# First query and key projections in two halves of 256 tokens ahead of the values, in a transformer block on eight cores

## The chip, the cores and the metric

One Trainium2 chip, eight cores, one batch element of 512 tokens on each; the program is the same on all cores and they share nothing but the memory they load from. The metric is the device time of the slowest core in microseconds (us). The kernel before takes 336.55 us (median of three runs, 336.52 to 336.59).

## The reference

```
xn  = (x - mean) / sqrt(var + 1e-5)                 # 512 tokens x 512, no gain or bias
q,k,v = xn @ Wq.T, xn @ Wk.T, xn @ Wv.T             # 16 heads of 128; rope on q and k
attn  = softmax(causal(q @ k.T * 128**-0.5))
y     = (attn @ v) / 3 @ Wo.T
h     = silu(xn @ gate_w.T * gate_s) * (xn @ up_w.T * up_s)     # 1408 wide, ternary weights
out   = x + y + h @ down_w.T * down_s
```

All arrays are f32. The kernel keeps f32 accuracy by cutting each operand into a high part (rounded to fp32r by ScalarE) and a low part (the rest, a subtraction on VectorE or GpSimd) and taking three products: high by high, high by low, low by high.

## The kernel before, in words

The program is written by hand, one instruction list for each engine, with semaphores between them; nothing reorders it.

**Weights.** They are cut into 97 "units" of 128 x 512 (`unit_order`). SyncE loads each into one of five staging tiles (`w_stage`), `ACT` writes its high part into a place (`w_ring`), and VectorE or GpSimd (`LO_ON`, by `lo_engine`) subtracts to get the low part. SyncE may reuse a staging tile when the low part is done. Units 0 to 3 are the four contraction blocks of the values for heads 0 to 3, units 4 and 5 the query and key of head 0; units 6 and 7 the query and key of head 1. Twelve units belong to the start.

**The start.** x comes in four tiles of 128 tokens. For each tile t VectorE takes statistics (`statistics`, L888; `variance`, L892 and L894, which adds epsilon), GpSimd takes the inverse root (`root`, L804), VectorE normalises (`normalise`, L901) into one of two buffers, TensorE transposes it against an identity matrix (`transpose_x`, L425, four blocks of 128 x 128), ScalarE writes the high part of the transposed tile (`split_x`, L666), VectorE the low part (L907). TensorE meanwhile runs `warm_up` (19 products of 256 columns on zeros, L420), then the transposes of tiles 0 and 1, the values of token tile 0 and half of tile 1 (`high_values`, `low_values`, L441), the transposes of tiles 2 and 3, the rest of tile 1, the query and the key of head 0 over all 512 tokens (`project`, 12 products of 512 columns each), and the values of tiles 2 and 3. Then `scores(0)` (L481) begins the loop over heads.

**PSUM.** Eight banks: three for scores, `p_q`, `p_k`, `p_v`, `p_y`, `p_o`. The values of tiles 0 and 2 go to `p_y`, those of 1 and 3 to `p_v`; the transposes of x use the three score banks and `p_o`.

**What orders the loads.** SyncE's one queue: x tile 0, the identity (64 KB), x tile 1, units 0 to 3, x tiles 2 and 3, units 4 and 5, the cosine, sine and mask tables, and from then on a unit whenever a staging tile is free.

**The loop.** For each head: scores, the next head's query and key, transposes of the probabilities, a tile of values or of the output projection, attention times values. Then the output projection and the gated layers. L216 is the helper `products`, that issues the three products of an operand pair.

## Time and profile before

| | |
|---|---|
| runs | 336.55 us median, 336.52 to 336.59 |
| profiled execution | 336.18 us |
| its span (first to last instruction) on the slowest core | 334.0 us, core 6; the cores lie from 332.4 to 334.0 |
| TensorE busy | 324.4 us (97% of the span) |
| VectorE, ScalarE, GpSimd busy | 218.6, 210.3, 171.8 us |
| start of the first scores, core 6 | 30.39 us |

The profiled execution's time lies 2.18 us above its slowest span, and 0.37 us under the median of the runs. Times in the rows are us from a core's first instruction. Two matmuls overlap, so a group of n products shows n gaps and one tail.

### The profile page before, as it was taken

To read this page: it belongs to the slowest core of one execution; us is meant where nothing else is said; L and a number is where in the kernel's file an instruction comes from. 1 tells how busy PE (TensorE), PEld (TensorE's weight loads), DVE (VectorE), ACT (ScalarE), POOL (GpSimd) and SP (SyncE) were. 2 spreads that over 40 slices of the span, in tenths; PEclk is the share of its full clock that TensorE was granted. 3 is DMA by queue.
4 is the path that set the end of the run, shared out by engine and by line. 5 is a ranking of instruction groups with operands and counts; after the bars stand their busy time and mean duration, and the time that the engine had idled before them with its cause. 6 is when DMAs were issued, how large, how long until landed. Compare 5 with 4: busy or idle time off the path is not lost.

```text
span 334.0 us, 4824 instructions; the slowest of 8 cores (332.4 to 334.0 us)
## 1 busy us (share of the span) xinstructions
PE 324.4 (97%) x1617; PEld 274.7 (82%) x1617; DVE 218.6 (65%) x459; ACT 210.3 (63%) x457; POOL 171.8 (51%) x177
## 2 busy tenths in 40 slices
PE   5999999999999999999999999999999999999993
PEld 4778888888888888888888888888888878878882
DVE  3767767578666665758564746689899975661343
ACT  1468667679856565778474748598888775642320
POOL 1634665555975353586644445778978542310003
PEclk9699999999999999999999999999999999999998
DMA  7870330322741202145503010548547486000003
GB/s 176 221 209 33 96 65 0 64 65 62 137 127 52 65 2 63 31 96 126 128 0 63 4 63 0 121 124 188 137 127 166 99 189 180 31 0 0 2 0 130
DMA packets 15881, 28.72 MB, mean 86 GB/s; under 512 B 1904, under 2 KB 2032, under 8 KB 15856
## 3 DMA queue, kind: packets, MB, share of 16 engines
q1 hardware_dynamic: 15856, 28.40, 34.4%
q8 instruction: 15, 0.25, 0.4%
q14 instruction: 10, 0.08, 0.1%
HBM read 27.34 MB, written 1.05 MB: 85 GB/s over the span
## 4 chain that ended last, share of the span: by engine, by line
PE 83%; issue 11%; DMA 2%; POOL 2%; ACT 1%; SPq 0%; POOLq 0%; DVE 0%; ACTq 0%; DVEq 0%
PE p_v L216 14%; PE p_q L216 14%; PE p_k L216 14%; PE p_o L216 12%; PE p_sc L481 9%; PE p_y L511 9%; PE p_sc L493 5%; DMA w_stage<-in_w 2%; PE p_y L441 1%; PE p_y L216 1%; PE p_v L441 1%; PE p_sc L216 1%; POOL w_ring L798 1%; POOL acc L846 1%; ACT w_ring L662 1%
## 5 line engine op out<-in xcount | busy, mean ns | idle before, releaser
L798 POOL TENSOR_TENSOR w_ring<-w_stage,w_ring 128x512 fp32r<-128x512 f32 x60 | 76.7, 1296 | 54.1 <-ACT w_ring L662 54.1
L816 POOL TENSOR_TENSOR swap<-swap,sin 64x512 f32<-64x512 f32 x32 | 41.6, 1300 | 30.2 <-ACT swap L672 30.1
L662 ACT ACTIVATE w_ring<-w_stage 128x512 fp32r<-128x512 f32 x85 | 48.9, 628 | 11.1 <-DMA w_stage<-in_w 11.0
L216 PE MATMUL p_q<-xt,w_ring 128*128 128x512 f32 x216 | 52.4, 391 | 0.0
L216 PE MATMUL p_k<-xt,w_ring 128*128 128x512 f32 x216 | 52.1, 389 | 0.0
L682 ACT ACTIVATE probs<-probs,neg_max 128x512 f32<-128x512 f32 (+1 forms) x64 | 35.2, 553 | 25.8 <-DVE neg_max L917 25.8
L811 POOL TENSOR_SCALAR probs<-probs,inv_sum 128x512 f32<-128x512 f32 (+1 forms) x64 | 36.6, 589 | 28.2 <-DVE inv_sum L924 28.2
L917 DVE CUSTOM_DVE_ANT_0 probs<-p_sc,mask 128x512 f32<-128x512 f32 (+1 forms) x64 | 28.9, 489 | 30.4 <-PE p_sc L481 28.7
L216 PEld LDWEIGHTS p_k<-xt,w_ring 128*128 128x128 f32 x216 | 40.5, 188 | 8.4
L216 PEld LDWEIGHTS p_q<-xt,w_ring 128*128 128x128 f32 x216 | 39.5, 188 | 7.6
L216 PE MATMUL p_v<-w_ring,xt 128*128 128x512 f32 x156 | 38.8, 397 | 0.0
L216 PE MATMUL p_o<-w_ring,y 128*128 128x512 f32 x156 | 38.1, 393 | 0.0
L511 PEld LDWEIGHTS p_y<-probs_t,v 128*128 128x128 f32 x192 | 30.6, 189 | 3.4 <-DVE probs_t L938 0.2
L481 PE MATMUL p_sc<-qk 128*128 128x512 f32 (+2 forms) x192 | 33.1, 321 | 0.0
L511 PE MATMUL p_y<-probs_t,v 128*128 128x512 f32 (+2 forms) x192 | 33.0, 321 | 0.0
L216 PEld LDWEIGHTS p_o<-w_ring,y 128*128 128x128 f32 x156 | 28.5, 188 | 5.5
L216 PEld LDWEIGHTS p_v<-w_ring,xt 128*128 128x128 f32 x156 | 28.4, 188 | 5.5
L481 PEld LDWEIGHTS p_sc<-qk 128*128 128x128 f32 x192 | 30.1, 189 | 2.8 <-DVE qk L938 0.2
L938 DVE TENSOR_TENSOR probs_t<-p_sc,probs_t 128x512 fp32r<-128x512 f32 (+1 forms) x48 | 27.0, 589 | 0.0
L853 DVE TENSOR_TENSOR w_ring<-w_stage,w_ring 128x512 fp32r<-128x512 f32 x25 | 23.8, 956 | 0.8 <-ACT w_ring L662 0.8
L690 ACT ACTIVATE probs_t<-p_sc 128x512 fp32r<-128x512 f32 (+1 forms) x48 | 23.5, 535 | 0.4
L928 DVE TENSOR_TENSOR p_q<-p_q,cos 64x512 f32<-64x512 f32 x16 | 11.1, 691 | 18.4 <-ACT swap L672 18.3
(127 smaller groups left out, 472.6 us busy)
## 6 DMA issues: line engine op xcount, KB each, us to landing
w_stage<-in_w SPq DMA_DIRECT2D x97, 256.0 KB, 3.7
acc<-in_x SPq DMA_DIRECT2D x4, 256.0 KB, 6.3
out<-acc SPq DMA_DIRECT2D x4, 256.0 KB, 2.8
mask<-in_const SPq DMA_DIRECT2D x1, 256.0 KB, 5.6
down_s<-in_down_s SPq DMA_DIRECT2D x1, 256.0 KB, 4.2
cos<-in_const SPq DMA_DIRECT2D x1, 128.0 KB, 3.2
sin<-in_const SPq DMA_DIRECT2D x1, 128.0 KB, 4.4
ident<-in_const SPq DMA_DIRECT2D x1, 64.0 KB, 2.3
```

Of the source, the lines that this page charges most:

```text
L216: mm = pe.matmul(out, w(a), x(b), start=start and i == 0, stop=stop and i == len(passes) - 1)
L481: mm = pe.matmul(p_sc[bank][:, at:at + width], qk[:, 0, q_part, i * P:(i + 1) * P], qk[:, 1, k_part, 0:width], start=q_part == LO, stop=k_ ...
L511: mm = pe.matmul(p_y[:, j * P:], v[:, g % 2, v_part, j, h * DH:(h + 1) * DH], probs_t[:, p_part, cols], start=j == first and v_part == LO, ...
L662: nc.scalar.activation(w_part(u, HI), stage[:, u % STAGES], ACT.Copy).then_inc(w_hi, 1)
L682: nc.scalar.activation(probs[:, cols], probs[:, cols], ACT.Exp, bias=neg_max[:, r:r + 1], scale=-1.0, accum_out=row_sum[:, r:r + 1]).then_ ...
L690: nc.scalar.activation(probs_t[:, HI, cols], p_sc[bank][:, 0:width], ACT.Copy).then_inc(pt_hi, 1)
L798: nc.gpsimd.tensor_tensor(w_part(u, LO), stage[:, u % STAGES], w_part(u, HI).bitcast(F32), ALU.subtract).then_inc(w_lo["pool"], 1)
L811: nc.gpsimd.tensor_scalar(probs[:, cols], probs[:, cols], inv_sum[:, r:r + 1], 1.0, ALU.mult, ALU.mult).then_inc(prob_done, 1)
L816: nc.gpsimd.tensor_tensor(swap[0:2 * ROT, c], swap[0:2 * ROT, c], sin[:], ALU.mult).then_inc(qk_sin[c], 1)
L853: nc.vector.tensor_tensor(w_part(u, LO), stage[:, u % STAGES], w_part(u, HI).bitcast(F32), ALU.subtract).then_inc(w_lo["dve"], 1)
L917: nc.vector.tensor_tensor_reduce(out=probs[:, score_cols(i)], in0=p_sc[bank][:, at:at + width], in1=mask[:, T - width:], scale=-SCALE, sca ...
L938: nc.vector.tensor_tensor(to, bank, hi.bitcast(F32), ALU.subtract).then_inc(signal, 1)
```

## The change

Six parts go together.

1. **Order on TensorE.** Query and key of head 0 become units 0 and 1 and are computed ahead of the values, in two halves of 256 tokens (`first_pass`, `first_high`, `first_low_query`, `first_low_inputs`, `first_low_key`): the first half needs only x tiles 0 and 1. The transposes of tiles 2 and 3 lie inside and behind the first half; four products of each of value tiles 0 and 1 lie between the halves, the other eight of each behind.
2. **Warm-up in three stretches**, 24, 6 and 3 products, with the transposes of tiles 0 and 1 between.
3. **GpSimd** adds the epsilon (`root`), makes the identity and the mask with `affine_select`, and does its second and third low split only when all four x tiles are normalised. The sixth unit's low split goes to VectorE.
4. **VectorE** no longer does weights between tile 0 and tile 2; its order is tiles 0 and 1 complete, then 2 and 3, with one weight split between their normalisations.
5. **Loads**: neither identity nor mask is loaded; the tile of the mask is a sixth staging tile for unit 5, and the mask is made there when its low part is done. x tiles 2 and 3 come ahead of units 2 and 3.
6. **A third bank**: the values of tiles 0 to 3 go to `p_y`, `p_v`, `p_o`, `p_y`.

```diff
 def unit_order():
-    units = [("v", 0, k) for k in range(KD)] + [("q", 0, 0), ("k", 0, 0)]
+    units = [("q", 0, 0), ("k", 0, 0)] + [("v", 0, k) for k in range(KD)]
...
-WARM_UPS = 19
+WARM_UPS = [24, 6, 3]
...
 def lo_engine(u):
     point = POINT[u]
+    if u <= SPARE_UNIT:
+        return "pool" if u in (0, 2, 3) else "dve"
...
         def v_bank(g, t):
-            return p_y if g == 0 and t % 2 == 0 else p_v
+            return [p_y, p_v, p_o, p_y][t] if g == 0 else p_v
...
             load_x(0)
-            sp.dma_start(ident[:], const_dram[:, C_IDENT:C_IDENT + P]).then_inc(ident_in, 16)
             load_x(1)
             load_unit(0)
             load_unit(1)
+            load_x(2)
+            load_x(3)
             load_unit(2)
             load_unit(3)
-            load_x(2)
-            load_x(3)
             load_unit(4)
             load_unit(5)
...
+            def first_pass(part, c, x_part, w_part, start=False, stop=False):
+                cols = slice(2 * part * P, 2 * (part + 1) * P)
+                for k in range(KD):
+                    mm = pe.matmul(p_qk[c][:, cols], w_of(w_part, "qk"[c], 0, 0)[:, k * DH:(k + 1) * DH],
+                                   xt[:, x_part, k, cols], start=start and k == 0, stop=stop and k == KD - 1)
+                return mm
+
+            def first_high(part):
+                pe.wait_ge(tr_hi, 2 * part + 2)
+                for c in range(2):
+                    pe.wait_ge(w_hi, INDEX["qk"[c], 0, 0] + 1)
+                    first_pass(part, c, HI, HI, start=True)
+
+            def first_low_query(part):
+                wait_unit("q", 0, 0)
+                first_pass(part, 0, HI, LO)
+
+            def first_low_inputs(part):
+                pe.wait_ge(tr_lo, 2 * part + 2)
+                mm = first_pass(part, 0, LO, HI, stop=True)
+                if part:
+                    mm.then_inc(qk_done[0], 1)
+                first_pass(part, 1, LO, HI)
+
+            def first_low_key(part):
+                wait_unit("k", 0, 0)
+                mm = first_pass(part, 1, HI, LO, stop=True)
+                if part:
+                    mm.then_inc(qk_done[1], 1)
...
-            warm_up()
-            pe.wait_ge(ident_in, 16)
+            warm_up(0)
+            pe.wait_ge(const_set, 4)
             transpose_x(0)
+            warm_up(1)
             transpose_x(1)
-            high_values(0)
-            low_values(0)
-            high_values(1)
+            warm_up(2)
+            first_high(0)
+            first_low_query(0)
+            first_low_inputs(0)
             transpose_x(2)
+            first_low_key(0)
             transpose_x(3)
-            low_values(1)
-            project(0, 0)
-            project(0, 1)
+            high_values(0, range(2))
+            high_values(1, range(2))
+            first_high(1)
+            first_low_query(1)
+            first_low_inputs(1)
+            first_low_key(1)
+            for t in range(2):
+                high_values(t, range(2, KD))
+                low_values(t)
             values(0, 2)
             values(0, 3)
...
             first = units_at(START)
-            split_units(first[0:2])
+            split_units(first[0:1])
             split_x(0)
-            split_units(first[2:4])
             split_x(1)
-            split_units(first[4:5])
+            split_units(first[1:3])
             split_x(2)
+            split_units(first[3:4])
             split_x(3)
...
+            nc.gpsimd.memset(ident[:], 1.0).then_inc(const_set, 1)
+            pool.wait_ge(const_set, 3)
+            nc.gpsimd.affine_select(ident[:], ident[:], pattern=[[-1, P]], compare_op=ALU.is_equal, fill=0.0,
+                                    base=0, channel_multiplier=1).then_inc(const_set, 1)
...
             def root(t):
 
+                pool.wait_ge(ag, t + 1)
+                nc.gpsimd.tensor_scalar(veps[:, t:t + 1], mv[:, t, 1:2], EPS, 1.0, ALU.add, ALU.mult).then_inc(ve, 1)
                 pool.wait_ge(ve, t + 1)
...
             root(0)
             root(1)
             split_w(first[0])
-            split_w(first[1])
             root(2)
             root(3)
+            pool.wait_ge(xn_done, TT)
+            split_w(first[1])
             split_w(first[2])
-            split_w(first[3])
-            pool.wait_ge(tables_in, 48)
+            pool.wait_ge(tables_in, 32)
             times_sin(0, 0)
             times_sin(1, 0)
+            make_mask()
```

TensorE, from the program's first instruction to the first scores; `p_q` and `p_k` are the banks of query and key, `p_y`, `p_v` and `p_o` those of the values, L425 (L451 now) the transposes of x. Before:

```order
1 L420 MATMUL p_o<-y 128x256 x19
2 L425 MATMUL p_sc<-ident,probs 128x128 x8
3 L441 MATMUL p_y<-w_ring,xt 128x512 x12
4 L441 MATMUL p_v<-w_ring,xt 128x512 x4
5 L425 MATMUL p_sc<-ident,probs 128x128 x4
6 L425 MATMUL p_o<-ident,probs 128x128 x4
7 L441 MATMUL p_v<-w_ring,xt 128x512 x8
8 L216 MATMUL p_q<-xt,w_ring 128x512 x12
9 L216 MATMUL p_k<-xt,w_ring 128x512 x12
10 L216 MATMUL p_y<-w_ring,xt 128x512 x12
11 L216 MATMUL p_v<-w_ring,xt 128x512 x12
```

and now, from the transposes of tile 1 on:

```order
4 L451 MATMUL p_sc<-ident,probs 128x128 x4
5 L446 MATMUL p_o<-y 128x256 x3
6 L457 MATMUL p_q<-xt,w_ring 128x256 x4
7 L457 MATMUL p_k<-xt,w_ring 128x256 x4
8 L457 MATMUL p_q<-xt,w_ring 128x256 x8
9 L457 MATMUL p_k<-xt,w_ring 128x256 x4
10 L451 MATMUL p_sc<-ident,probs 128x128 x4
11 L457 MATMUL p_k<-xt,w_ring 128x256 x4
12 L451 MATMUL p_o<-ident,probs 128x128 x4
13 L497 MATMUL p_y<-w_ring,xt 128x512 x4
14 L497 MATMUL p_v<-w_ring,xt 128x512 x4
15 L457 MATMUL p_q<-xt,w_ring 128x256 x4
```

What stood as 24 products of 512 columns behind 24 products of the values is now 48 of 256, half of them ahead of every value.

VectorE, from the low part of weights and tile 0 to the last low part of x (L901, now L976, normalises; L907, now L982, is the low part of x; L853, now L930, that of a weight). Before:

```order
9 L901 TENSOR_SCALAR probs<-acc,mv,rstd 128x512
10 L853 TENSOR_TENSOR w_ring<-w_stage,w_ring 128x512
11 L907 TENSOR_TENSOR xt<-p_sc,xt 128x4x128
12 L888 BN_STATS stats<-acc 128x6
13 L853 TENSOR_TENSOR w_ring<-w_stage,w_ring 128x512
14 L892 BN_AGGR mv<-stats 128x2
15 L894 TENSOR_SCALAR veps<-mv 128x1
16 L888 BN_STATS stats<-acc 128x6
17 L892 BN_AGGR mv<-stats 128x2
18 L894 TENSOR_SCALAR veps<-mv 128x1
19 L901 TENSOR_SCALAR probs<-acc,mv,rstd 128x512 x2
20 L907 TENSOR_TENSOR xt<-p_sc,xt 128x4x128 x2
```

and now:

```order
7 L976 TENSOR_SCALAR probs<-acc,mv,rstd 128x512
8 L982 TENSOR_TENSOR xt<-p_sc,xt 128x4x128 x2
9 L965 BN_STATS stats<-acc 128x6
10 L969 BN_AGGR mv<-stats 128x2
11 L965 BN_STATS stats<-acc 128x6
12 L969 BN_AGGR mv<-stats 128x2
13 L976 TENSOR_SCALAR probs<-acc,mv,rstd 128x512
14 L930 TENSOR_TENSOR w_ring<-w_stage,w_ring 128x512
15 L976 TENSOR_SCALAR probs<-acc,mv,rstd 128x512
16 L982 TENSOR_TENSOR xt<-p_sc,xt 128x4x128
```

The statistics of tile 2 now stand behind the low parts of both tile 0 and tile 1, and one weight split instead of two lies ahead of the last normalisation.

## Rows read from the trace of the kernel before

**Rows 1.** The page: engines' busy time
```profile
PE 324.4 (97%) x1617; PEld 274.7 (82%) x1617; DVE 218.6 (65%) x459; ACT 210.3 (63%) x457; POOL 171.8 (51%) x177
```

**Rows 2.** Busy time by stretch, core 6 (PEclk is the column after POOL's)
```profile
12.00:13.00 1.00, 1.00 (x4) 0.71 (x4) 1.00 (x2) 0.46 (x2) 0.53 (x1) 0.50 0.87 250
15.00:16.00 1.00, 1.00 (x6) 0.82 (x5) 0.61 (x1) 0.00 (x0) 1.00 (x2) 1.00 0.66 178
31.00:80.00 49.00, 49.00 (x263) 42.38 (x262) 34.39 (x82) 35.64 (x83) 28.45 (x33) 1.00 0.25 60
```

**Rows 3.** Spans of the slower cores
```profile
core 2: 333.7 us, clock 0.996
core 3: 333.9 us, clock 0.989
core 6: 334.0 us, clock 0.987
```

**Rows 4.** Timeline of TensorE, core 3 (start, length, line, tiles)
```profile
1.18 4.42 PE L420 MATMUL p_o<-y 128*128 128x256 f32 x19 [1.18 <-DVE y L990]
7.94 0.63 PE L425 MATMUL p_sc<-ident,probs 128*128 128x128 f32 x4 [2.34 <-DVE probs L901]
11.04 5.41 PE L441 MATMUL p_y<-w_ring,xt 128*128 128x512 f32 x12
...
30.90 0.39 PE L481 MATMUL p_sc<-qk 128*128 128x512 f32 x1
```

**Rows 5.** The same of cores 2 and 6, start of the first scores
```profile
30.41 0.84 PE L481 MATMUL p_sc<-qk 128*128 128x512 f32 x3
30.39 2.06 PE L481 MATMUL p_sc<-qk 128*128 128x512 f32 x12
```

**Rows 6.** Timeline of VectorE: normalisation of tile 1 on core 2, of tiles 1 and 3 on core 3
```profile
8.69 1.48 DVE L901 TENSOR_SCALAR probs<-acc,mv,rstd 128x512 f32<-128x512 f32 x1 [0.67 <-POOL rstd L804]
...
8.74 1.48 DVE L901 TENSOR_SCALAR probs<-acc,mv,rstd 128x512 f32<-128x512 f32 x1 [0.67 <-POOL rstd L804]
...
14.82 1.49 DVE L901 TENSOR_SCALAR probs<-acc,mv,rstd 128x512 f32<-128x512 f32 x1 [0.45 <-POOL rstd L804]
```

**Rows 7.** Timelines of core 6: VectorE's tiles 0 to 2, then ScalarE's high part of x
```profile
8.86 0.55 DVE L901 TENSOR_SCALAR probs<-acc,mv,rstd 128x512 f32<-128x512 f32 x1 [0.67 <-POOL rstd L804]
...
11.31 0.68 DVE L907 TENSOR_TENSOR xt<-p_sc,xt 128x512 fp32r<-128x512 f32 x1
11.91 0.68 DVE L888 BATCH_NORM_STATS2 stats<-acc 128x6 f32<-128x512 f32 x1
...
13.11 0.17 DVE L892 BATCH_NORM_AGGREGATE mv<-stats 128x2 f32<-128x6 f32 x1
...
10.04 0.58 ACT L666 ACTIVATE xt<-p_sc 128x512 fp32r<-128x512 f32 x1
```

**Rows 8.** Timeline of GpSimd: root of core 6's tile 2, core 3's first weight split
```profile
13.54 0.55 POOL L804 TENSOR_TENSOR rstd<-veps,half 128x1 f32<-128x1 f32 x1 [1.01 <-DVE veps L894]
8.67 1.26 POOL L798 TENSOR_TENSOR w_ring<-w_stage,w_ring 128x512 fp32r<-128x512 f32 x1
```

**Rows 9.** Groups by form, whole span, core 6 (busy us, mean ns)
```profile
L481 PE MATMUL p_sc<-qk 128*128 128x512 f32 x48 | 13.6, 392 | 0.0
L481 PE MATMUL p_sc<-qk 128*128 128x256 f32 x48 | 9.2, 300 | 0.0
L811 POOL TENSOR_SCALAR probs<-probs,inv_sum 128x512 f32<-128x512 f32 x16 | 11.5, 720 | 28.2 <-DVE inv_sum L924 28.2
L811 POOL TENSOR_SCALAR probs<-probs,inv_sum 128x256 f32<-128x256 f32 x16 | 8.0, 503 | 0.0
```

**Rows 10.** The chain in order of time, core 6: key of head 0, transposes of x
```profile
16.48 0.44 PE p_sc L425 x4
22.39 2.72 PE p_k L216 x12
```

**Rows 11.** Timeline of SyncE's queue, core 6: the identity's load
```profile
1.17 0.42 SPq L386 DMA_DIRECT2D ident<-in_const  x1
```

More of the change, by code:

```diff
@@ L299, in build @@
         x_in = [sem(f"x_in{t}") for t in range(TT)]
-        ident_in = sem("ident_in")
         tables_in = sem("tables_in")
         scales_in = sem("scales_in")
-        w_in = [sem(f"w_in{i}") for i in range(STAGES)]
+        w_in = [sem(f"w_in{i}") for i in range(STAGES + 1)]
         w_hi = sem("w_hi")
@@ L389, in _ @@
             load_unit(1)
+            load_x(2)
+            load_x(3)
             load_unit(2)
             load_unit(3)
[L392 to L393 removed]
             load_unit(4)
             load_unit(5)
[L396 to L398 removed]
+            for dst, at in ((cos, C_COS), (sin, C_SIN)):
+                sp.dma_start(dst[:], const_dram[:, at:at + T]).then_inc(tables_in, 16)
             for u in range(6, len(UNITS)):
@@ L415, in wait_unit, with warm_up @@
                 pe.wait_ge(w_lo[LO_ON[u]], nth(u))
-            def warm_up():
+            def warm_up(part):
                 pe.wait_ge(warm_set, 1)
-                for _ in range(WARM_UPS):
+                for _ in range(WARM_UPS[part]):
                     pe.matmul(p_o[:, 0:2 * P], y[:, 0, HI, 0, 0:P], y[:, 0, HI, 0, 0:2 * P], start=True, stop=True)
@@ L997, in _ @@
             normalise(1)
[L998 removed]
             split_x(0)
+            split_x(1)
             statistics(2)
[L1001 removed]
             variance(2)
@@ L1017, in _ @@
             times_cos(1, 0)
+            split_v(0, 0)
             split_qk(0, 0)
             rope(1, 0)
+            split_v(0, 1)
+            split_qk(1, 0)
+            split_w(first[3])
             split_v(0, 2)
-            split_qk(1, 0)
             sizes = [i for i in range(3 * J) if SIZE_ON[i] == "dve"]
```

83 lines of the change are left out of this document (46 added, 37 removed).

## The prediction

> **What bounds the kernel now.** The page comes first: TensorE is busy 97% of the span [rows 1]. Busy time by stretch then says where the other 3% lies: from 31 to 80 us TensorE is busy 49.00 of 49.00 us at the full clock [rows 2], and the list of waits has no entry for it after 31 us on cores 3, 4 or 6. So all that follows the first scores is bound by TensorE's own work, and what is won or lost before them arrives at the end undiminished. The time at which the first scores start, "the head", is what the change can move. It is 30.90 us on core 3, 30.41 on core 2, 30.39 on core 6 [rows 4, 5], and those cores' spans are 333.9, 333.7 and 334.0 [rows 3].
>
> The timeline says what a head is made of. 48 products of the values and 24 of query and key at the full-clock pace of 2.72/12 = 0.227 us [rows 10] are 16.3 us. The rest is waiting for x, transposes, and the clock: on core 6 the granted clock is 0.50 (1.2 GHz) around 12 us and full (2.4 GHz) from 15 us on [rows 2]; on core 3 the twelve products begun at 11.04 took 5.41 us [rows 4], twice the 2.72 of later. TensorE had stood idle between the warm-up and the first transposes (2.34 us on core 3, the bracket in [rows 4]).
>
> VectorE's timeline gives a second thing, two kinds of core. On cores 2 and 3 the normalisation of tile 1 lasts 1.48 us, on core 6 0.55 [rows 6, 7]. On core 3 GpSimd's first weight split runs from 8.67 to 9.93 [rows 8], and the normalisation begun at 8.74 ends just behind it, at 10.22: it is held. Cores 0 and 4 are of the held kind too, 1, 5 and 7 of the other. Tile 3's normalisation is held on all (1.49, [rows 6]).
>
> **The change, part by part.**
>
> *Work.* 24 products of 512 columns become 48 of 256. Two gaps and a tail make each group of three: for 256 columns (9.2/16 - 0.300)/2 = 0.1375 us a product, for 512 (13.6/16 - 0.392)/2 = 0.229 [rows 9]. Half of 0.227 would be 0.1135, the lower bound, 0.1375 the upper. I take 0.1375, a measured pace at full clock: 48 x 0.1375 = 6.6 against 5.45, so +1.15 us of work, +0.58 in the second half, which lies on the path. The Trainium skill (TensorE: Matmul & The Clock Gate, Back-to-back issue gap) gives 262 cycles for 256 columns at full clock, 109 ns; by it the second half would cost 0.68 us less than by the row. The row has weights loaded for each product, as here, so it decides.
>
> *Loads.* The identity's issue leaves the queue ahead of tile 1 (0.42 us plus its gap, [rows 11]): between 0 and 0.47 us for all that follows; I take 0.3.
>
> *Epsilon on GpSimd.* From the aggregate's end (13.28) to the root's start (13.54) is 0.26 us now, by VectorE [rows 7, 8]. A scalar operation of one column on GpSimd is not in the trace: its forms take 720 ns for 512 columns and 503 for 256 [rows 9], so about 0.29 for none; bounds 0.1 and the root's 0.55. With hand-overs that is +0.15 a tile (-0.05 to +0.4).
>
> *Tile 1 ready.* So normalisation of tile 1 ends 0.15 us earlier than before, -0.3 + 0.15. GpSimd's first split still follows the second root directly, released by the same event as the normalisation; where weight 0 is there, it still holds it. Nothing in the change cures the held cores.
>
> *From tile 1 to tile 3.* This is the chain that the change shortens. End of normalisation 1; transposes 0.05 + 0.63 at full clock [rows 4]; ScalarE's high part 0.03 + 0.58; hand-over 0.05: 1.34. VectorE's low part of tile 1 and the statistics of tile 2 start 0.60 apart [rows 7]. From the statistics' start: 0.68 + 0.05 to the aggregate, 0.17, then GpSimd 0.09 + 0.29 + 0.05 + 0.55 (root, [rows 8]), 0.04: 1.92 to normalisation 2, whose next start is 0.45 on, one weight split 0.65, normalisation 3 0.6: 3.65. In all 1.34 + 0.60 + 3.65 = 5.6 us. Before it was 16.31 - 10.22 = 6.1 on core 3 [rows 6]. GpSimd does no weight there, so nothing is held.
>
> *From tile 3 to the scores.* 0.05 + 0.44 for four transposes [rows 10]; eight products of the values 1.81; second half of query and key 24 x 0.1375 = 3.30; 16 products 3.63; 24 products 5.45: 14.7 us, without a wait, if the clock is full.
>
> *Does TensorE reach tile 3's transposes in time?* On core 3 tile 1's high part is ready at 10.22 - 0.15 + 1.3 = 11.4. The first half is 24 x 0.1375 = 3.3, two transposes 0.9: 15.6, and tile 3 is ready at 10.07 + 5.6 = 15.7. At full clock, just; at half clock, no (rival C).
>
> *The head, core by core*: end of normalisation 1, less 0.15, plus 5.6, plus 14.7. Core 3: 10.22 + 20.15 = 30.4, -0.5. Core 2: 10.17 + 20.15 = 30.3, -0.1. Core 6: 9.41 + 20.15 = 29.6, -0.8. The spans become 333.4, 333.6 and 333.2; cores 0 and 4, held as well but with heads an us shorter than core 3's, get some 0.4 later by the same sum and stay below these. The slowest span goes from 334.0 to 333.6: **-0.4 us**.
>
> *At no cost.* Identity: cleared and selected on GpSimd by a form not in the trace, between 0.1 (a memset) and 1.3 us (a whole split, [rows 8]); tile 0's transposes come near 7.9. Mask: up to 2.6 us on GpSimd behind the key's sine; that ends about 5 us ahead of the scores, the mask is due at 31, and the split of head 1's query, queued behind it, at 32. Without that cover each us would be a us. GpSimd's second and third low splits (units 2 and 3) wait for tile 3, end by 18.5, are due at 22; their staging tiles are refilled 3 us later than before for weights due past 35. Value tile 2 no longer waits for a low part of value 0, nor did TensorE wait for it.
>
> **The sum.** 336.18 (the profiled execution) - 0.4 = 335.8; the median of the runs lies 0.37 higher, so 336.15, rounded to **336.2 us**. A measurement of this kernel tells 0.2% (0.67 us) from no change, 335.88 to 337.22, and the forecast lies inside: no measurable change. Its own range is 335.9 to 337.2.
>
> **The rivals.**
>
> *A, the splits do not meet.* If the first weight's high part comes after normalisation 1 has begun on cores 2 and 3 too, as on core 6, 0.93 us is won there: 29.4 and 29.5, spans 332.7 and 332.5, and core 6 is slowest at 333.2, -0.8: 335.75. For it: which core is held hangs on when two loads land, and the loads move. Against: the two move together. 0.20.
>
> *B, half products cost half.* 24 x 0.024 = 0.58 less on every core: 335.6. For it: the row's three follow 128-column products. Against: it is the same pace in two places of the loop. 0.15. A and B together give 335.2.
>
> *C, slower: TensorE's clock is at 1.2 GHz through the first half.* Now a low clock costs little where tile 3 sets the pace; here it would. The warm-up's pace is (4.42 - 0.42)/18 = 0.222 us for 256 columns [rows 4]. On core 3 24 x 0.222 = 5.3 from 11.4, plus 1.5 for two slow transposes, is 18.2, where 16.2 was reckoned: +2.0 at least, head 32.4, +1.5, or 338.0; half of it gives 337.3. It decides as soon as one slow core is in it. For it: after the warm-up come transposes and short stretches with waits between, and the kernel before lost the clock in such a stretch on core 6 at 7.9 us. Against: 14 more warm-up products lie in just these gaps. The Trainium skill (the same page, Part 4, PE-mode transpose) says that transposes do not count as TensorE being busy; by it the three short stretches hold only nine warm-up products, and the time would be C's. No row parts the two. 0.28.
>
> *D, the change does not do what it says*: query and key ahead of the values buy nothing where everything waits for tile 3 anyway. That is the forecast's own half; it needs no other number.
>
> **The numbers.** Forecast 0.37 at 336.2; A 0.20 and B 0.15 are faster, C 0.28 slower. The range goes from both A and B with a full 0.47 of the load, 335.0, to most of C, 337.7.
>
> **What would show it.** Right: L457's 256-column groups at 0.1375 a product; the high part of tile 1 near 11.4 on held cores, tile 3 normalised 5.6 us after tile 1; no idle TensorE from there; a first scores row between 29.5 and 30.5. Wrong: a granted clock of 0.50 past 12 us with twenty-four products taking over 5 us (C); no normalisation of 1.48 (A); 24 products in 2.7 (B); any wait of TensorE behind the scores, for the mask or head 1's weights, would break the claim that only the head moves.

## The result and the profile after

The changed kernel takes 334.60 us (median of six runs; five lie from 334.30 to 335.11), the kernel before 336.53 beside it. The ratio is 0.9957, 95% interval 0.9944 to 0.9971: 1.4 us less (1.0 to 1.9), more than the 0.2% that can be told from no change. The two medians lie further apart, 1.93 us; measured again on another chip (below) the ratio is 0.9946, 1.8 us. (Some executions of both kernels take far longer, up to 380 us, because dies run at a lower clock; the ratios, and the times given for the experiments, leave them out.) The profiled execution took 334.33 us, 1.85 less than before.

The page after, TensorE's busy time and the granted clock in 40 slices:

```profile
PE 323.7 (97%) x1655; PEld 275.9 (83%) x1655; DVE 216.3 (65%) x455; ACT 210.4 (63%) x457; POOL 173.0 (52%) x185
PEclk9999999999999999999999999999999999999999
```

The spans of the cores compared before [rows 3], and of the one that is slowest now:

```profile
core 2: 332.0 us, clock 0.997
core 3: 330.5 us, clock 1.000
...
core 6: 331.9 us, clock 0.997
core 7: 332.5 us, clock 1.000
```

Core 3's span became 3.4 us shorter, the slowest span only 1.5 (334.0 to 332.5). TensorE's timeline on core 3 (start, length, line, tiles) answers to [rows 4]:

```profile
1.26 5.34 PE L446 MATMUL p_o<-y 128*128 128x256 f32 x24 [1.26 <-DVE y L1067]
6.43 0.60 PE L451 MATMUL p_sc<-ident,probs 128*128 128x128 f32 x4
...
8.87 0.74 PE L457 MATMUL p_q<-xt,w_ring 128*128 128x256 f32 x4 [0.33 <-ACT xt L730]
...
11.91 0.66 PE L451 MATMUL p_sc<-ident,probs 128*128 128x128 f32 x4 [0.35 <-DVE probs L976]
12.51 0.75 PE L457 MATMUL p_k<-xt,w_ring 128*128 128x256 f32 x4
13.09 0.60 PE L451 MATMUL p_o<-ident,probs 128*128 128x128 f32 x4
13.45 1.29 PE L497 MATMUL p_y<-w_ring,xt 128*128 128x512 f32 x4
...
15.49 0.64 PE L457 MATMUL p_q<-xt,w_ring 128*128 128x256 f32 x4
...
17.41 1.12 PE L457 MATMUL p_k<-xt,w_ring 128*128 128x256 f32 x8
18.37 2.00 PE L497 MATMUL p_y<-w_ring,xt 128*128 128x512 f32 x8
20.21 1.98 PE L497 MATMUL p_v<-w_ring,xt 128*128 128x512 f32 x8
...
27.46 2.06 PE L536 MATMUL p_sc<-qk 128*128 128x512 f32 x12
```

There is no idle time from 12.51 to the scores, the warm-up runs straight into the transposes where TensorE stood idle for 2.34 us before (on other cores it still waits, up to 0.8 us), and the scores start at 27.46, not 30.90. On cores 0 to 7 they start at 27.49, 28.83, 27.89, 27.46, 27.61, 27.81, 27.89 and 28.96 (mean 27.99; before 29.77, 30.05, 30.41, 30.90, 29.42, 29.95, 30.39, 30.07, mean 30.12). Span less this start is 302.9 to 304.1, before it was 302.7 to 303.7: within the spans only the head moved. The slowest core had a head of 30.39 (core 6) and has 28.96 (core 7): 1.43 us, nearly all of the 1.5 by which the slowest span fell. The rest of the 1.85 us lies outside the spans: the execution's time is 1.83 us above its slowest span, where it was 2.18.

VectorE's timeline on core 3, statistics of tiles 0 and 1, then the normalisations of tiles 1 and 3 (for [rows 6]), and behind them the statistics of tile 1 and its normalisation on core 7:

```profile
3.46 0.69 DVE L965 BATCH_NORM_STATS2 stats<-acc 128x6 f32<-128x512 f32 x1 [2.26 <-DMA acc<-in_x]
...
4.29 0.66 DVE L965 BATCH_NORM_STATS2 stats<-acc 128x6 f32<-128x512 f32 x1
...
6.93 0.55 DVE L976 TENSOR_SCALAR probs<-acc,mv,rstd 128x512 f32<-128x512 f32 x1 [0.96 <-POOL rstd L880]
...
12.37 0.54 DVE L976 TENSOR_SCALAR probs<-acc,mv,rstd 128x512 f32<-128x512 f32 x1
...
4.77 0.66 DVE L965 BATCH_NORM_STATS2 stats<-acc 128x6 f32<-128x512 f32 x1
...
7.41 1.58 DVE L976 TENSOR_SCALAR probs<-acc,mv,rstd 128x512 f32<-128x512 f32 x1 [0.96 <-POOL rstd L880]
```

In the trace of before, the same place of core 3 read:

```profile
6.65 0.69 DVE L888 BATCH_NORM_STATS2 stats<-acc 128x6 f32<-128x512 f32 x1 [2.05 <-DMA acc<-in_x]
```

Tile 1 arrived 3.14 us behind tile 0 then (6.65 less 3.51), and VectorE waited 2.05 us for its load. Now it has landed when tile 0's statistics are done: the next one starts 0.83 us on and waits for nothing. Over the eight cores the two starts lay 1.02 to 3.40 us apart, 2.48 in the mean; now 0.82 to 1.41, mean 0.98. That is the larger part of what core 3 won (2.36 of 3.44 us). It is not so on every core: core 5's two starts lay 1.02 us apart before as well, its tile 1 was normalised only 0.3 us earlier than before (7.82 for 8.11), and its head still came 2.14 us earlier.

GpSimd's timeline on core 3 (identity; epsilon and root of tile 1; first weight split) and, last, the first split on core 7:

```profile
1.15 0.29 POOL L860 TENSOR_SCALAR_AFFINE_SELECT ident<-ident 128x128 f32<-128x128 f32 x1
...
6.06 0.19 POOL L878 TENSOR_SCALAR veps<-mv 128x1 f32<-128x1 f32 x1 [0.76 <-DVE mv L969]
6.34 0.55 POOL L880 TENSOR_TENSOR rstd<-veps,half 128x1 f32<-128x1 f32 x1
7.75 1.28 POOL L872 TENSOR_TENSOR w_ring<-w_stage,w_ring 128x512 fp32r<-128x512 f32 x1 [0.86 <-ACT w_ring L726]
...
7.44 1.26 POOL L872 TENSOR_TENSOR w_ring<-w_stage,w_ring 128x512 fp32r<-128x512 f32 x1
```

On core 3 the split begins behind the normalisation (6.93 to 7.48), which takes 0.55 us. On core 7 it begins 0.03 us after it, and the normalisation ends 0.29 us behind the split, at 8.99: it is held, that is, drawn out by the split as in [rows 6]. Core 1 is the other held core; these two have the latest heads.

### The profile page after: what moved, and what is told of

Read it like the earlier page. It is cut to its first block, busy times and chain, and to the rows that moved or that the text cites. A ratio compares the mean times of both kernels' runs of the same rounds, so it can differ in the third digit from the quotient of the medians.

```text
span 332.5 us, 4902 instructions; the slowest of 8 cores (330.5 to 332.5 us)
## 1 busy us (share of the span) xinstructions
PE 323.7 (97%) x1655; PEld 275.9 (83%) x1655; DVE 216.3 (65%) x455; ACT 210.4 (63%) x457; POOL 173.0 (52%) x185
## 3 DMA queue, kind: packets, MB, share of 16 engines
HBM read 27.01 MB, written 1.05 MB: 84 GB/s over the span
## 4 chain that ended last, share of the span: by engine, by line
PE 82%; issue 11%; POOL 2%; DVE 2%; DMA 1%; ACT 1%; POOLq 0%; ACTq 0%; DVEq 0%
PE p_v L232 14%; PE p_q L232 13%; PE p_k L232 13%; PE p_o L232 13%; PE p_sc L536 9%; PE p_y L566 9%; PE p_sc L548 5%; PE p_y L232 1%; DMA acc<-in_x 1%; PE p_sc L232 1%; PE p_y L497 1%; PE p_v L497 1%; POOL w_ring L872 1%; DVE probs L976 1%; POOL acc L923 1%
## 5 line engine op out<-in xcount | busy, mean ns | idle before, releaser
L887 POOL TENSOR_SCALAR probs<-probs,inv_sum 128x512 f32<-128x512 f32 (+1 forms) x64 | 36.7, 590 | 29.4 <-DVE inv_sum L1001 29.4
L232 PE MATMUL p_q<-xt,w_ring 128*128 128x512 f32 x204 | 49.5, 391 | 0.0
L232 PE MATMUL p_k<-xt,w_ring 128*128 128x512 f32 x204 | 49.2, 389 | 0.0
L994 DVE CUSTOM_DVE_ANT_0 probs<-p_sc,mask 128x512 f32<-128x512 f32 (+1 forms) x64 | 28.9, 489 | 30.2 <-PE p_sc L536 28.7
L232 PEld LDWEIGHTS p_k<-xt,w_ring 128*128 128x128 f32 x204 | 38.3, 188 | 7.9
L232 PEld LDWEIGHTS p_q<-xt,w_ring 128*128 128x128 f32 x204 | 37.3, 188 | 7.2
L232 PE MATMUL p_v<-w_ring,xt 128*128 128x512 f32 x144 | 35.9, 398 | 0.0
L232 PEld LDWEIGHTS p_v<-w_ring,xt 128*128 128x128 f32 x144 | 26.2, 188 | 5.0
L930 DVE TENSOR_TENSOR w_ring<-w_stage,w_ring 128x512 fp32r<-128x512 f32 x24 | 23.7, 991 | 0.3 <-ACT w_ring L726 0.3
```

The source lines that it names most:

```text
L232: mm = pe.matmul(out, w(a), x(b), start=start and i == 0, stop=stop and i == len(passes) - 1)
L887: nc.gpsimd.tensor_scalar(probs[:, cols], probs[:, cols], inv_sum[:, r:r + 1], 1.0, ALU.mult, ALU.mult).then_inc(prob_done, 1)
L930: nc.vector.tensor_tensor(w_part(u, LO), staged(u), w_part(u, HI).bitcast(F32), ALU.subtract).then_inc(w_lo["dve"], 1)
L994: nc.vector.tensor_tensor_reduce(out=probs[:, score_cols(i)], in0=p_sc[bank][:, at:at + width], in1=mask[:, T - width:], scale=-SCALE, sca ...
```

## The experiments

Theories at the outset. **L**: the gain is the earlier load of x tile 1. **C**: it is the longer, split warm-up, which keeps the clock at 2.4 GHz through the head. **O**: it is the order (first half early, GpSimd's splits out of the way, the third bank). A "head" below is the start of the first scores, read from the one profiled execution of each kernel; times are compared by ratios to the kernel before on the same chip. A difference of 0.001 between two ratios is 0.34 us.

### The load

**Back in (changed kernel):**

```diff
             load_x(0)
+            sp.dma_start(spare[0:128, 0:128], const_dram[0:128, 2 * T:2 * T + 128]).then_inc(spare_in, 16)
             load_x(1)
```

> The changed kernel, with a load of 128 rows of 512 bytes put back between x tiles 0 and 1, into a tile that nothing reads. Theory L: tile 1's statistics start 1 to 2 us later (5.5 to 6.8), the normalisation of tile 1 is held to about 1.5 us on several cores, the first scores start 1 to 1.5 us later, and 0.8 to 1.5 us of the gain go: 335.6 to 336.6. Theories C and O: the extra load costs its queue slot, under 0.4 us: 335.1 to 335.5.

Measured 338.07 us, ratio 1.0050 [1.0037, 1.0063], 3.1 us above the changed kernel by the ratios, where theory L had expected 0.8 to 1.5; heads 28.9 to 31.6. VectorE and TensorE on core 3, then a stretch of TensorE there (busy time of PE, PEld, DVE, ACT, POOL, then the granted clock):

```profile
7.38 0.69 DVE L968 BATCH_NORM_STATS2 stats<-acc 128x6 f32<-128x512 f32 x1 [2.95 <-DMA acc<-in_x]
...
8.67 1.09 PE L454 MATMUL p_sc<-ident,probs 128*128 128x128 f32 x4 [3.03 <-DVE probs L979]
...
9.00:11.00 2.00, 2.00 (x10) 1.75 (x8) 1.43 (x2) 0.60 (x1) 1.78 (x2) 0.50 1.16 262
```

The load alone brings back the late tile, the idle TensorE, and the low clock: one load loses more than the whole gain. L's mechanism holds, and it is not separate from C: the longer warm-up does not keep the clock if tile 1 is 3 us late. The late tile is most of the price, though: on core 3 the scores start 20.49 us behind the end of tile 1's normalisation (11.06 to 31.55), in the changed kernel 19.98 (7.48 to 27.46).

**Out of the kernel before (identity made on GpSimd, nothing else):**

```diff
-            sp.dma_start(ident[:], const_dram[:, C_IDENT:C_IDENT + P]).then_inc(ident_in, 16)
...
+            nc.gpsimd.affine_select(ident[:], ident[:], pattern=[[-1, P]], compare_op=ALU.is_equal, fill=0.0,
+                                    base=0, channel_multiplier=1).then_inc(const_set, 1)
```

> The kernel before, with the identity made by GpSimd (memset and affine_select) instead of loaded; nothing else. Theory L (the identity's load, ahead of x tile 1 in the queue, was what made tile 1 late): statistics of tile 1 start by 4.8 us on most cores instead of 5.1 to 6.8, and the time falls by 0.3 to 1.0 us, less than the change's 1.45, since tile 3 still waits behind two weight splits and the clock still drops. Theory C (the gain is the clock kept at full through the start): tile 1 may come early but the time stays within 0.3 us of 336.5. Theory O (the gain is the new order on TensorE and VectorE): same as C.

336.05 us (the kernel before 336.33 beside it), ratio 0.9983 [0.9966, 0.9999]: about 0.6 us of gain, barely told from none; heads 29.2 to 31.4 (mean 29.73). Tile 1's statistics are early on all cores (1.02 us behind tile 0's). The early load alone does not give the whole gain: core 1 then waits 2.87 us for x tile 2, which stands behind units 2 and 3 in the old queue, and tile 3's normalisation is held on seven of eight cores:

```profile
12.55 0.69 DVE L889 BATCH_NORM_STATS2 stats<-acc 128x6 f32<-128x512 f32 x1 [2.87 <-DMA acc<-in_x]
...
16.05 1.49 DVE L902 TENSOR_SCALAR probs<-acc,mv,rstd 128x512 f32<-128x512 f32 x1 [0.45 <-POOL rstd L805]
```

**The same 64 KB in 32 rows of 2 KB** (half of the cosine table, loaded there and not later):

```diff
             load_x(0)
+            sp.dma_start(cos[0:ROT], const_dram[0:ROT, C_COS:C_COS + T]).then_inc(tables_in, 16)
             load_x(1)
```

> The changed kernel with a load of the same 64 KB between x tile 0 and x tile 1 as the old identity was, but in 32 rows of 2 KB and not 128 rows of 512 B (it is half of the cosine table, so no byte is loaded in addition). Theory 'bytes' (64 KB more ahead of tile 1's 256 KB): tile 1's statistics as late as with the load of 128 rows, 6.2 to 7.4 us on most cores, and the time 337.5 to 338.5. Theory 'packets' (the many short packets delay tile 1): they stay at 4.3 to 5.0 us, and the time at 334.8 to 335.5. A third outcome, that any extra load in the queue between them costs the half of it: statistics at 5 to 6 us and 335.5 to 337.

337.12 us, ratio 1.0038 [1.0024, 1.0053], 3.1 us above the changed kernel repeated beside it. Tile 1's statistics stand 0.8 to 3.2 us behind tile 0's (mean 2.1; with 128 rows of 512 B 0.9 to 3.9, mean 2.6). Two of eight cores had tile 1 in time. By these two profiles the number of packets could be a third of the delay; the kernel's time shows none of it (3.1 us with either load). That either load ahead of tile 1 costs this is what remains; whether by its bytes or by being one more transfer was not told apart.

One profile of each kernel says little of so unequal a delay, all of them together more: with a load between the two tiles tile 1's statistics start over 2 us behind tile 0's on 16 of 24 cores (three kernels), without one on 5 of 88 (eleven kernels). The load makes it frequent; it is not the only thing that does it.

### The warm-up and the clock

```diff
-WARM_UPS = [24, 6, 3]
+WARM_UPS = [19, 0, 0]
```

> The changed kernel with one warm-up of 19 products, as before, and none between the transposes. Theory C: the granted clock falls to 0.50 on most cores before 10 us, the twenty-four products of the first half take over 4.5 us, the first scores start 1 to 2 us later, and the time is 336 to 337.5. Theory L: tile 1 now comes so early that the idle stretches are short; the clock stays up on half of the cores, the slowest core loses 0 to 1 us: 335.1 to 336.1.

337.01 us, ratio 1.0014 [1.0001, 1.0026], 1.9 us above the changed kernel; heads 29.4 to 31.1. TensorE on core 3, and two stretches:

```profile
9.50 1.19 PE L457 MATMUL p_q<-xt,w_ring 128*128 128x256 f32 x4 [0.73 <-issue]
...
11.34 1.91 PE L457 MATMUL p_q<-xt,w_ring 128*128 128x256 f32 x8
...
9.00:11.00 2.00, 1.50 (x7) 1.53 (x8) 1.81 (x5) 0.92 (x2) 0.41 (x1) 0.50 0.95 298
...
15.00:17.00 2.00, 1.96 (x12) 1.46 (x12) 1.29 (x2) 2.00 (x5) 1.04 (x1) 1.00 1.09 183
```

x is as early as in the changed kernel (tile 1 normalised from 6.98), yet the first half's eight products take 1.91 us in place of 1.12. This is rival C's mechanism, with its price, and what the 14 products more (five in the first stretch, nine between the transposes) prevent. After the 19 products TensorE was idle for 1.04 us, did four transposes, was idle for 0.96, did four more, of 1.09 us now, and was at 1.2 GHz. The Trainium skill (TensorE: Matmul & The Clock Gate, Part 4, PE-mode transpose) says that transposes do not count as TensorE being busy. This run is in line with that, but it has idle time beside the transposes and does not part the two. The prediction had worked out from that rule that the changed kernel's time would be C's, and that did not come: its clock stayed at 2.4 GHz.

**The old order, with the identity on GpSimd and the new warm-ups:**

```diff
-WARM_UPS = 19
+WARM_UPS = [24, 6, 3]
...
-            warm_up()
+            warm_up(0)
...
             transpose_x(0)
+            warm_up(1)
             transpose_x(1)
+            warm_up(2)
             high_values(0)
```

> The kernel before, with the identity made on GpSimd (no load of it) and the changed kernel's warm-ups: 24 products, then 6 after the first tile's transposes and 3 after the second's. The order of query, key and values, the GpSimd splits, epsilon on VectorE, the loads' order and two value banks stay as before. Identity alone gave 336.33 us here (the changed kernel about 335.1 on the scale of 336.5). Theory L+C (the gain is the early load of x tile 1 and the clock held at 2.4 GHz): the transposes of tile 0 and the first value products run at the full clock, heads of 28 to 29 us, and the time is 335.0 to 335.5, nearly all of the changed kernel's gain. Theory O (order, splits and bank pay too): 335.8 to 336.4, with the normalisation of tile 3 still held for about 1.5 us by a GpSimd split and PE idle between the values of tiles 0 and 1 and the last transposes.

Only one of its eight executions counts, so that it has no ratio: 336.1 us (the kernel before 335.85 beside it). In the profile cores 0 to 5, at a clock of 0.996 or more, span 330.8 to 333.0, with heads of 28.2 to 29.3 (mean 28.85). On core 3 the clock is full from 5 us on, and still tile 3 is normalised 2.5 us later than in the changed kernel:

```profile
7.17 1.65 DVE L904 TENSOR_SCALAR probs<-acc,mv,rstd 128x512 f32<-128x512 f32 x1 [0.67 <-POOL rstd L807]
...
13.97 1.48 DVE L904 TENSOR_SCALAR probs<-acc,mv,rstd 128x512 f32<-128x512 f32 x1 [0.44 <-POOL rstd L807]
```

By this profile L and C together make about 1.3 us of the 2.1 by which the mean head fell; tile 3's normalisation is still held, on seven of eight cores, and O has the other 0.9. The spans of all executions give L and C less. Over the cores of dies whose clocks are all above 0.98 the mean span is 332.50 us here (32 cores) against 333.01 for the kernel before beside it, 0.5 less; with the identity alone it is 0.5 less too (332.92 against 333.43), and in the changed kernel measured again 1.5 (331.46 against 333.00). So in the old order the longer warm-up won nothing that these spans show, while the new order loses 1.9 us without it. The reason stands in the heads: in the old order the scores start 13.5 us behind the end of tile 3's normalisation, on these six cores at the full clock and just so on seven of eight in the kernel before, whose first twelve value products ran at a low clock (4.1 to 5.2 us). Tile 3 sets the pace there, not TensorE. By the spans O is not the smaller part, and it needs L and C to pay.

### GpSimd's splits

**Second and third split early again (changed kernel):**

```diff
             split_w(first[0])
+            split_w(first[1])
             root(2)
             root(3)
-            pool.wait_ge(xn_done, TT)
-            split_w(first[1])
             split_w(first[2])
```

> The changed kernel, with GpSimd's second split back ahead of the roots of tiles 2 and 3 and its third straight behind them, without the wait for the normalised x. If the wait pays because a GpSimd split holds VectorE's normalisation (1.48 us for 0.55), the normalisations of tiles 2 and 3 are held once or twice: head 0.9 to 1.9 us later, 336.0 to 337.0. If the weights' low parts are what PE waits for, they come some 3 us earlier and the time falls: 334.5 to 335.0. If both cancel: 335.1.

336.71 us, ratio 1.0033 [1.0011, 1.0054], 2.6 us above the changed kernel; heads 29.1 to 31.2. GpSimd on core 2, then VectorE's normalisation of tile 2:

```profile
11.42 1.28 POOL L872 TENSOR_TENSOR w_ring<-w_stage,w_ring 128x512 fp32r<-128x512 f32 x1 [2.20 <-ACT w_ring L726]
12.78 0.19 POOL L878 TENSOR_SCALAR veps<-mv 128x1 f32<-128x1 f32 x1
...
13.64 0.55 DVE L975 TENSOR_SCALAR probs<-acc,mv,rstd 128x512 f32<-128x512 f32 x1 [1.93 <-POOL rstd L880]
```

The price is above the 0.9 to 1.9 us expected, and the reason is another. No normalisation of tile 2 or 3 was held; GpSimd waited 2.20 us in its queue for the second weight's high part (which ScalarE cut at 10.71, when its load had landed), and tile 2's root stood behind that. Its mean and variance had been there since 10.91. TensorE meanwhile waited 2.11 us for tile 2, and its clock fell behind that wait (0.57 in the mean from 14 to 16 us): from the end of tile 3's normalisation (15.24) to the scores core 2 takes 15.81 us for the changed kernel's 14.55.

**The first split waits until tiles 0 and 1 are normalised:**

```diff
             root(1)
+            pool.wait_ge(xn_done, 2)
             split_w(first[0])
```

> The changed kernel, but GpSimd's first weight split waits until x tile 1 is normalised. If the held normalisation still sets the slowest core (core 7 in the profile: 1.58 us and a first scores row 1.0 to 1.5 us behind the others), no normalisation is over 0.6 us, the spread of the cores' spans shrinks and the time falls by 0.3 to 0.9 us below the changed kernel (334.2 to 334.8 on a scale where it is 335.1). If the held core is an accident of one execution, no difference beyond 0.3 us.

334.37 us, ratio 0.9944 [0.9931, 0.9957]. Tile 1's normalisation took 0.55 us on all eight cores (1.48 or more on two to four of them in the changed kernel's two profiles). Heads 27.7 to 28.9: the latest are now cores 4 and 0, on which x tile 1 landed late (2.4 us behind tile 0). The gain over the changed kernel, 0.4 us, lies inside the intervals.

### Halves, bank, epsilon

**Query and key over 512 tokens at once** (where the second half stands; nothing between tile 1's transposes and tile 2's):

```diff
-                cols = slice(2 * part * P, 2 * (part + 1) * P)
+                cols = slice(0, T)
...
-            first_high(0)
-            first_low_query(0)
-            first_low_inputs(0)
             transpose_x(2)
-            first_low_key(0)
             transpose_x(3)
```

> The changed kernel with query and key of head 0 over all 512 tokens at once, after all four transposes, where the second half stands now (24 products of 512 columns in place of 48 of 256). PE then has nothing but transposes between tile 1's transposes and tile 3's. At 0.12 us for a half product and 0.22 to 0.24 for a whole one the products cost the same. Theory 'halves fill a gap': the 2.9 us of the first half move behind the last transposes and the first scores start 1 to 3 us later, 336.1 to 338; the clock may drop as well, which adds 1 or more. Theory 'the path to the first scores is the chain of VectorE and ScalarE from tile 3': PE has slack there and the time stays within 0.4 us, 334.9 to 335.5.

339.15 us, ratio 1.0090 [1.0075, 1.0106], 4.5 us above the changed kernel (1 to 3 were expected, and 1 or more on top if the clock dropped, as it did): the dearest part to take away. TensorE on core 3:

```profile
12.05 0.66 PE L451 MATMUL p_sc<-ident,probs 128*128 128x128 f32 x4 [3.37 <-DVE probs L972]
13.11 1.11 PE L451 MATMUL p_o<-ident,probs 128*128 128x128 f32 x4 [0.40 <-DVE probs L972]
13.88 2.05 PE L497 MATMUL p_y<-w_ring,xt 128*128 128x512 f32 x4
...
16.97 1.07 PE L457 MATMUL p_q<-xt,w_ring 128*128 128x512 f32 x4
...
22.41 1.98 PE L497 MATMUL p_y<-w_ring,xt 128*128 128x512 f32 x8
...
31.48 2.06 PE L536 MATMUL p_sc<-qk 128*128 128x512 f32 x12
```

Tile 3 is normalised when it was (12.51), but 18.97 us lie between that and the scores, where the changed kernel has 15.09 (27.46 less 12.37). Of the 3.9 us 2.6 are the first half's work, which the gap of 3.37 us no longer hides (24 whole products from 16.97 to 22.41, 5.44, against 2.88), and 1.05 the eight value products before them, 3.09 us for 2.04, because the clock, still full in the gap, stood at 0.50 from 13 to 16 us, right behind it. This run leaves the gap empty. It does not show what the new order is worth against the old one, which had products of the values there.

**Two banks for the values:**

```diff
-            return [p_y, p_v, p_o, p_y][t] if g == 0 else p_v
+            return p_y if g == 0 and t % 2 == 0 else p_v
...
-                if g or t == TT - 1:
-                    pe.wait_ge(v_lo, TT * g + t if g else 1)
+                pe.wait_ge(v_lo, TT * g + t if g else t - 1)
```

> The changed kernel with the third value bank undone: tiles 0 and 2 share one bank, 1 and 3 the other, with the waits of before. If the bank matters, values of tile 2 wait for ScalarE's and VectorE's reading of tile 0's, some 0.5 to 1.2 us on PE, and the first scores start that much later: 335.6 to 336.3 on the scale of 336.5 for before. If VectorE's rope and split work ends the head anyway (the first scores wait for the split of key), the time stays within 0.3 us of the changed kernel, about 335.1.

334.92 us, ratio 0.9970 [0.9959, 0.9982]. TensorE on core 2:

```profile
20.73 1.98 PE L497 MATMUL p_v<-w_ring,xt 128*128 128x512 f32 x8
22.78 3.01 PE L232 MATMUL p_y<-w_ring,xt 128*128 128x512 f32 x12
25.63 2.88 PE L232 MATMUL p_v<-w_ring,xt 128*128 128x512 f32 x12
28.35 2.06 PE L535 MATMUL p_sc<-qk 128*128 128x512 f32 x12
```

From the eight products to the scores are 7.62 us, in the changed kernel 7.25 on cores 2 and 3 (20.21 to 27.46 on core 3): 2.05 to the next group in place of 1.81, and 2.85 for that in place of 2.72. The bank is worth 0.37 us of head; the ratios differ by the same 0.4, but their intervals overlap.

**Epsilon on VectorE again:**

```diff
             def root(t):
-                pool.wait_ge(ag, t + 1)
-                nc.gpsimd.tensor_scalar(veps[:, t:t + 1], mv[:, t, 1:2], EPS, 1.0, ALU.add, ALU.mult).then_inc(ve, 1)
...
+                dve.wait_ge(ag, t + 1)
+                nc.vector.tensor_scalar(veps[:, t:t + 1], mv[:, t, 1:2], EPS, None, ALU.add).then_inc(ve, 1)
```

> The changed kernel with the epsilon added on VectorE again, in front of the semaphore that GpSimd's root waits for (0.15 us there, and GpSimd's 0.19 us goes). Tile by tile the chain mean and variance, epsilon, root, normalisation gets longer or shorter by what one operation of one column and its semaphore cost on the one engine and the other. Where the operation alone counts: within 0.1 us a tile, and a ratio to the kernel before as the changed kernel's (0.9957), within 0.001. Where the hop between engines counts: the time from the variance's start to the normalisation's start (1.13 us in the changed kernel for tile 1, 7.01 less 5.88) falls by 0.2 us or more, and the first scores start 0.2 to 0.5 us earlier.

334.56 us, ratio 0.9953 [0.9939, 0.9966] beside 0.9946 for the changed kernel on the same chip: no difference. VectorE on core 0, statistics of tile 0 and normalisation of tile 1:

```profile
3.33 0.69 DVE L963 BATCH_NORM_STATS2 stats<-acc 128x6 f32<-128x512 f32 x1 [2.13 <-DMA acc<-in_x]
...
6.61 0.55 DVE L976 TENSOR_SCALAR probs<-acc,mv,rstd 128x512 f32<-128x512 f32 x1 [0.67 <-POOL rstd L878]
```

Between the two starts lie 3.28 us, in the changed kernel 3.47 (core 3, 3.46 to 6.93): the epsilon on GpSimd makes tile 1 0.19 us later, 0.1 for each tile. From tile 1's normalisation to the end of tile 3's it gives that back, 5.43 us where this kernel has 5.62 on four cores, since VectorE has two operations less there. The mean head is 28.10 against 28.25 and 27.99 in the changed kernel's two profiles. So that edit was no part of the gain.

### The changed kernel again, and with two moves more

> The changed kernel once more, beside the three kernels below on one chip, so that they can be compared with it and not only with the kernel before. Its ratio was 0.9957 [0.9944, 0.9971]: expected 0.994 to 0.997, first scores at 27.5 to 29.0 us on the cores, tile 1's statistics directly behind tile 0's on most cores, the clock of the head at 2.4 GHz.

334.34 us, ratio 0.9946 [0.9931, 0.9961]; heads 27.4 to 29.1, four cores held (0, 4, 6, 7), and these have the four latest heads.

```diff
             root(1)
+            pool.wait_ge(xn_done, 2)
             split_w(first[0])
...
             split_x(0)
-            split_x(1)
             statistics(2)
             variance(2)
+            split_x(1)
             statistics(3)
```

> The changed kernel with two moves: GpSimd's first split waits until tiles 0 and 1 are normalised (as in the run before, where no normalisation was held), and VectorE takes tile 2's statistics and variance between the low parts of tiles 0 and 1, where it was idle for 0.4 to 0.8 us waiting for ScalarE. If tile 2's load has landed by 9 us, tile 3's normalisation comes 0.4 to 0.7 us earlier (5.4 us after tile 1's becomes 4.7 to 5.0), and the first scores too: ratio 0.992 to 0.994, 0.3 to 0.9 us faster than the changed kernel. If it has not, VectorE waits for it in front of tile 1's low part, PE's half products of the low inputs wait as well, and the time is the changed kernel's or up to 1 us more.

333.67 us (333.41 to 334.05), ratio 0.9924 [0.9911, 0.9938], the lowest of all; the changed kernel beside it ran from 333.68 to 335.03. The intervals overlap a little, so the difference of 0.7 us is likely and not shown, and the second move was not run without the first. VectorE on core 0:

```profile
7.19 0.55 DVE L977 TENSOR_SCALAR probs<-acc,mv,rstd 128x512 f32<-128x512 f32 x1 [0.96 <-POOL rstd L880]
7.69 0.69 DVE L983 TENSOR_TENSOR xt<-p_sc,xt 128x512 fp32r<-128x512 f32 x1
8.31 0.69 DVE L966 BATCH_NORM_STATS2 stats<-acc 128x6 f32<-128x512 f32 x1
...
12.13 0.55 DVE L977 TENSOR_SCALAR probs<-acc,mv,rstd 128x512 f32<-128x512 f32 x1 [0.45 <-POOL rstd L880]
```

Tile 3 follows tile 1 by 4.94 us (start to start) on four cores, where it was 5.44; on core 3 by 6.1, since the low part of tile 0 waits for ScalarE, and that for the first weight's load; on cores 6 and 7 by 6.0 to 6.2, since VectorE now waits for x tile 2's load. No normalisation of tile 1 is held. The latest head is core 1's, 28.55, where x tile 1 came 2.9 us behind tile 0. What is left to win in the head are loads that come in time.

## Why the prediction was right or wrong

The forecast had the direction right (0.4 us less) and the size wrong: it said no measurable change at 336.2, and the kernel is measurably faster, by 1.4 us. On the scale of the prediction's 336.55 the ratio gives 335.1, just inside the stated range, whose low end is 335.0; the second measurement, 0.9946, gives 334.7, just outside. That low end stood for rivals A and B together with the whole load slot, and what happened is another thing, so that the time lies in the range in part by luck.

- **What bounds it.** Right. 49.00 of 49.00 us from 31 to 80 us again, and within the spans every gain or loss above is a shift of the head.
- **Loads: the step that failed.** "Between 0 and 0.47 us; I take 0.3", reckoned from the time that the queue takes to issue a load. On core 3 tile 1's statistics start 2.36 us earlier (6.65 to 4.29), in the mean over the cores 1.40 (6.11 to 4.71). The load is issued only some 0.4 us earlier; what stood ahead of it delayed it by far more than a slot. The load put back, taken out of the kernel before, and in 32 rows all show it: 1.1 to 1.6 us between the two tiles in the mean over the cores. A bound taken from issue time was no bound on landing time; the row that would have shown it, VectorE's wait of 2.05 us for that load, stood in the trace of before.
- **Tile 1 ready, and rival A: also wrong.** "Nothing in the change cures the held cores": the four held cores of before (0, 2, 3, 4) are all free now, and cores 1 and 7, free before, are held (0, 4, 6 and 7 in the repeat). The mechanism was right, a GpSimd split that meets the normalisation; which core it strikes stands on a margin of tenths of a us. A's condition came true on cores 2 and 3, but its forecast had core 6 slowest, and the slowest core now is a newly held one. On core 7 tile 1 is done at 8.99, later than before (8.41), and the prediction's own sum for it, 8.41 + 20.15 = 28.6, lies 0.4 below its head of 28.96, next to A's price of 0.93 for a hold. Core 3 from here: 2.36 for the load, 0.93 for the hold, less 0.55 (0.45 because the normalisation of tile 0 now stands ahead of tile 1's mean and variance, 0.10 for the epsilon): tile 1 is done at 7.48, not 10.22.
- **What the two parts are worth.** Over the eight cores tile 1 is done 1.24 us earlier in the mean (9.26 to 8.02), and from there to the scores it takes 0.88 less (20.86 to 19.98, the same on every core now). For the slowest core, 6 before and 7 now, it is 0.42 and 1.01. So the load brought the slowest cores of before (2, 3 and 6) forward; the time won on the slowest core is mostly the shorter chain behind tile 1.
- **Epsilon.** Sized at +0.15 a tile, measured +0.1, and given back between tiles 1 and 3; without effect on the head.
- **Outside the spans.** The sum moved the slowest span alone and kept the 2.18 us above it. That is 1.83 now, and 1.79 to 1.89 in the mean of every experiment against 2.11 to 2.12 for the kernel before beside them: about 0.3 us of the gain lies there. No run shows why.
- **Tile 1 to tile 3.** 5.6 forecast, 5.43 measured (7.48 to 12.91 on core 3, 8.99 to 14.42 on core 7).
- **Tile 3 to the scores.** 14.7 forecast, 14.55 measured. Inside it the half product was mis-sized and another term covered that: the 24 took 15.49 to 18.37, 0.12 us each and not 0.1375, so that rival B (0.1135) was nearly right, 0.42 us less (the 109 ns of the Trainium skill, TensorE: Matmul & The Clock Gate, Back-to-back issue gap, which the prediction put aside for the row's pace, lie nearer to 0.12 than that pace); the transposes and eight value products before them took 0.3 more. That the sum came out is luck.
- **TensorE in time for tile 3.** "Just" is right: on core 3 tile 3 is normalised at 12.91, and TensorE, after a wait of 0.35 us for tile 2, comes to its transposes at 13.09.
- **Rival C**, with 0.28 the likeliest of the rivals, did not happen, but is real: with the old warm-ups it cost 1.9 us here, where 1.1 to 1.8 above the forecast had been reckoned. The sentence against it (14 more products in just these gaps) decides.
- **Rival D**, called the forecast's own half, is open. Behind tile 3's normalisation the changed kernel has 14.55 us to the scores and the old order 13.5, so TensorE's new order by itself makes the path behind tile 3 longer; what pays is that tile 3 comes earlier. The changed kernel with the values ahead of query and key was not run.
- **At no cost**: identity 0.20 us (memset) and 0.29, epsilon 0.19, mask done at 22.4, no wait of TensorE for any. Right.

## What to carry to other kernels

A small load ahead of the one that everything waits for can cost far more than its issue slot: read the consumer's wait in the trace, not the queue's issue time, and make constants on an idle engine. Edits at a kernel's start are not additive: of those undone alone one cost nothing and the others 0.4 to 4.5 us, although all together gained 1.4, since a late tile, an idle TensorE and a low clock follow from each other; judge them together. A wait placed in front of a helper engine's work can be worth more than the work done early, because what the other engines need next stands behind it in that queue. Filling an engine's idle time pays only where that engine is on the path afterwards: the warm-ups won nothing that the spans show in the old order and are worth 1.9 us in the new one.

## What the runs showed of the hardware

- 64 KB more ahead of a 256 KB load, eight cores loading at once, moved the start of the work on it by 1.1 us (32 rows) and 1.6 us (128 rows) in the mean and up to 3 us, very unequally between cores. The Trainium skill (DMA: Bandwidth & Descriptors, Latency and other measured facts) puts HBM's latency at 0.2 us on average and 2 us at high load. The spread is of that size; no run here shows the latency by itself.
- A VectorE normalisation of 0.55 us that meets a GpSimd subtraction of 1.26 to 1.30 us takes 1.47 to 1.65 us and ends 0.27 to 0.29 us behind it. The Trainium skill (SBUF — State Buffer, SBUF: two separate sides) has the two engines share a port pair that one of them locks for a whole instruction. By the Trainium skill whichever starts first has it. The rows agree for 59 of the 62 held normalisations of all profiles, whose split is recorded first, and in the other direction too: on core 2 of the changed kernel's repeat the normalisation leads by 0.17 us (7.15 and 7.32), takes 0.55 us, and the split takes 1.53. In the other three the normalisation is recorded 0.03 to 0.09 us ahead and is held all the same (7.41 and 7.44, core 7), so that starts so close do not say which of the two will wait.
- A 256-column product with its own weight load takes 0.12 us in a run of 24 at 2.4 GHz, 0.227 for 512 columns.
- GpSimd: one column of add and multiply 0.19 us, `affine_select` on 128 x 128 0.29 us, a memset of 128 x 512 0.54 us.
